# ScalarE clears each group's PSUM banks one group later in the build of a graph's matrices

## The diff under test

When ScalarE has copied group k of a unit, it now clears the banks of group k - 1, and not those of group k. It waits for the copy of group k - 1 ahead of that clear, and no longer for the copy that it has just issued. The first group of a unit is followed by no clear; the last is followed by two, the second behind a wait for its own copy.

```diff
                     act.copy(stage[half][:, :, k * GCOLS:(k + 1) * GCOLS].rearrange("p r (b j) -> p b r j", b=GROUP),
                              group_ps.rearrange("p b (r j) -> p b r j", j=WIN)).then_inc(copies_done, 1)
 
-                    act.wait_ge(copies_done, s * (4 * UGROUPS) + group + 1)
+                    if k > 0 and again(k - 1):
+                        act.wait_ge(copies_done, s * (4 * UGROUPS) + group)
+                        clear_to_loops((group - 1) % SETS * GROUP, group - 1 + SETS, s).then_inc(acc_free, 1)
                     if k == UGROUPS - 1:
+                        act.wait_ge(copies_done, s * (4 * UGROUPS) + group + 1)
                         act.sem_inc(unit_complete, 1)
-                    if again:
-                        clear_to_loops(first_bank, group + SETS, s).then_inc(acc_free, 1)
+                        if again(k):
+                            clear_to_loops(first_bank, group + SETS, s).then_inc(acc_free, 1)
+
+                def always(k):
+                    return True
...
-                            take_group(s, u4, k, ends[k - HALF], not final or k < UGROUPS - SETS)
+                            take_group(s, u4, k, ends[k - HALF], lambda k: not final or k < UGROUPS - SETS)
```

More of the change, by code:

```diff
@@ L898, in units_of @@
                             for k in range(HALF):
-                                take_group(s_of, following, k, ends[HALF + k], True)
+                                take_group(s_of, following, k, ends[HALF + k], always)
                 ends = ends_at(0, HALF)
@@ L903, in _ @@
                 for k in range(HALF):
-                    take_group(0, 0, k, ends[k], True)
+                    take_group(0, 0, k, ends[k], always)
                 with act.Fori(0, SUPERS - 1) as s:
```

## What the kernel has to compute

```python
def _spmm(src, dst, w, x, n):
    return jax.ops.segment_sum(w[:, None] * x[src], dst, num_segments=n)
...
    for W, b, g, be in ((W1, b1, g1, be1), (W2, b2, g2, be2)):
        agg = _spmm(src, dst, edge_weight, x, n)
        h = (x + agg) @ W + b
        x = jax.nn.gelu(_layer_norm(h, g, be), approximate=False)
...
        h = x @ W
        msg = h[src] * norm[:, None]
        out = jax.ops.segment_sum(msg, dst, num_segments=n_nodes)
```

## Where the time went without the edit

| what | value |
|---|---|
| median of 3 runs | 1823.51 us (1819.19 to 1825.63) |
| the profiled execution's own time | 1815.14 us |
| its span | 1813.4 us |
| PE, DVE, ACT busy over the span | 1692.1, 946.8, 569.0 us |
| the copies of line 878 | 200, mean 850 ns |
| the clears of line 822 | 200, mean 868 ns |
| the matmuls of line 2143, largest group of rows | 2400, mean 254 ns, pipelined |

### One profiled run, no edit

How to read it: one execution, slowest core, us unless ns; L and a number is a source line. 1 busy time by engine, 2 the same in 40 slices (tenths; PEclk the granted TensorE clock), 3 DMA queues, 4 the chain that set the end, 5 groups by cost and what they waited for, 6 DMA issues and landing times.

```text
span 1813.4 us, 30944 instructions
## 1 busy us (share of the span) xinstructions
PE 1692.1 (93%) x10117; PEld 1356.6 (75%) x10118; DVE 946.8 (52%) x1613; ACT 569.0 (31%) x854; POOL 187.8 (10%) x263
## 2 busy tenths in 40 slices
PE   6999999888889999999999999999999999998995
PEld 4898888887776777778777777866677777787784
DVE  7999999998873201111034434553413143345446
ACT  2135677788891000000011111144400000004442
POOL 4000000000001100000000000000000000153683
PEclk9999999999999999999999999999999999999998
DMA  4103334454459554455534434910064434434375
GB/s 98 1 23 132 134 163 191 194 215 202 196 238 362 156 160 130 141 156 149 158 114 127 125 110 127 220 72 0 18 208 152 137 108 126 144 122 132 106 244 180
DMA packets 136919, 261.73 MB, mean 144 GB/s; under 512 B 22236, under 2 KB 74735, under 8 KB 136606
## 3 DMA queue, kind: packets, MB, share of 16 engines
q1 hardware_dynamic: 116824, 237.02, 40.0%
q0 software_dynamic: 5808, 14.70, 2.2%
q10 hardware_dynamic: 14230, 9.29, 1.7%
HBM read 161.13 MB, written 108.09 MB: 148 GB/s over the span
## 4 chain that ended last, share of the span: by engine, by line
issue 55%; PE 29%; ACT 7%; DVE 4%; ACTq 1%; POOL 1%; DMA 1%; DVEq 1%; SPq 0%; POOLq 0%
PE ps L2143 11%; PE ps L2174 6%; ACT wide L878 4%; PE ps L2144 4%; ACT ps L822 3%; PE ps L2395 2%; PE ps L2379 2%; DVE act_c L1385 1%; PE ps L2042 1%; PE ps L2387 1%; ACTq L865 1%; PE ps L2371 1%; PE ps L2191 0%; PE ps L2203 0%; DVEq L1884 0%
## 5 line engine op out<-in xcount | busy, mean ns | idle before, releaser
L2174 PE MATMUL ps<-wide 128*128 128x320 f32 (+1 forms) x2000 | 534.9, 428 | 0.0
L2174 PEld LDWEIGHTS ps<-wide 128*128 128x128 f32 x2000 | 379.5, 191 | 141.8 <-ACT act_c L1001 0.3
L2143 PE MATMUL ps<-early,act_c 128*128 128x200 bf16 x2400 | 299.5, 254 | 46.7 <-ACT ps L822 28.9
L2143 PEld LDWEIGHTS ps<-early,act_c 128*128 128x128 bf16 x2400 | 222.9, 98 | 61.6 <-issue 59.9
L2174 PE MATMUL ps<-wide,act_a 128*128 128x320 f32 (+1 forms) x1000 | 264.4, 426 | 2.3 <-ACTq L910 1.7
L2174 PEld LDWEIGHTS ps<-wide,act_a 128*128 128x128 f32 x1000 | 189.8, 190 | 75.6 <-issue 3.6
L878 ACT COPY wide<-ps 128x832 f32<-128x832 f32 x200 | 169.9, 850 | 131.6 <-PE ps L2144 129.8
L822 ACT ACTIVATE ps<-wide 128x832 f32 (+1 forms) x200 | 173.4, 868 | 40.8 <-ACT wide L878 33.3
L1385 DVE TENSOR_TENSOR act_c<-act_a,pair_tab 128x3072 bf16<-128x3072 bf16 x98 | 169.8, 1752 | 21.2 <-PE ps L2144 21.2
L1513 DVE TENSOR_TENSOR wide<-ps,rows 128x1280 f32<-128x1280 f32 x10 | 14.9, 1493 | 283.5 <-PE ps L2191 283.4
L2143 PE MATMUL ps<-act_a,act_c 128*128 128x200 bf16 x1152 | 140.4, 251 | 13.5 <-issue 7.1
(11 more groups left out here) (264 smaller groups left out, 1784.0 us busy)
## 6 DMA issues: line engine op xcount, KB each, us to landing
wide<-weight_matrix SPq DMA_DIRECT2D x90, 800.0 KB, 4.5
wide<-count_matrix SPq DMA_DIRECT2D x45, 800.0 KB, 4.5
weight_matrix<-wide SPq DMA_DIRECT2D x60, 480.0 KB, 2.5
count_matrix<-wide SPq DMA_DIRECT2D x60, 480.0 KB, 2.6
weight_matrix<-wide SPq DMA_DIRECT2D x20, 560.0 KB, 2.7
count_matrix<-wide SPq DMA_DIRECT2D x20, 560.0 KB, 2.7
wide<-weight_matrix SPq DMA_DIRECT2D x20, 400.0 KB, 4.0
routed_tokens<-in_x_dram SPq DMA_DIRECT2D x2, 3072.0 KB, 28.2
```

What stands on the lines that cost most here:

```text
L2143: nc.tensor.matmul(weights, hot_parts[:, slot % PART_SLOTS, part, two, :, k], hot_key[mask_slot][:, mask_two, 0:WCOLS, k], start=False, st ...
L2174: i = nc.tensor.matmul(ps[:, 2 * sub + h, 0:n], features[:, q * QUADS + t, h * P:(h + 1) * P], moving, start=q == 0 and t == 0, stop=q == ...
```

## A guess before measuring

The prediction took ScalarE to limit, or share the limit of, the build stage's later half. It summed 9 + 2 - 4, 7 us less, to 1816.5 us, range 1806 to 1829 us.

## On the chip

Slower: a run takes 0.71% more time than it did.

The changed kernel took 1835.35 us in the median of 16 runs (1823.47 to 1837.72), the kernel before 1820.23 us in 16 runs (1815.36 to 1825.63). The ratio is 1.0071 with a 95% interval of 1.0054 to 1.0088: slower by 12.9 us (9.8 to 16.0), where 7 us less had been forecast.

The account below looks back on a forecast made before the run.

Parts of the forecast that it names:

- the limit of the later half: Later half of the build stage: ScalarE limits or shares the limit, waiting 20.0 us in 97 places between copy and clear.
- The 25.3 us: Build, 290 to 548 us: TensorE's wait for clears in the profile, taken as a sign that ScalarE limits.
- The loss of 4 us: Build, ScalarE's register loads: TensorE runs two groups ahead in place of three, 4 us of new waits over twenty units.
- One copy later: Build: each bank set comes back one copy later, so TensorE's lead over ScalarE falls from three groups to two.
- The gain of 9 + 2 us: Build: 9 us from waits saved between 290 and 490 us, 2 us in the last quarter.
- eight groups in ten: Looped part of the build: share of groups losing a 0.21 us wait, about 84 of 105 between 290 and 490 us.
- The forecast's way to the slower side: Build: lost set starves TensorE at every unit's load, 0.9 us twenty times, 18 against 11 gained, 1831 us; slower chance 0.18.
- That the groups grow smaller along the stage: Build: groups shrink, so 30 us hold 305 matmuls early but only 270 later, where VectorE has slack.
- the early part would not change: Early build: VectorE never rests while TensorE issues 305 matmuls in 30 us; ScalarE's limit was placed only in the later half.
- That what follows simply moves with the build's end: Behind the build stage: later work just shifts with the end of the build; no separate gain or loss counted.

Follow-up runs that it names:

- one that behaves as the kernel before: Kernel before with its old order, the clear's source address written ahead of the wait for the copy (compiled stream still computes it behind): 1818.66 us, ratio 0.9999.

## Review

### Why the prediction was wrong

The kernel became slower by 12.9 us and not faster by 7, because a set of PSUM banks that comes back one group later holds up TensorE's instruction stream. With that order alone, and ScalarE's wait for its own copy put back, the build ended 18.3 us later and the kernel took 1838.73 us; ScalarE's saved waits gave 5.4 us of it back, which leaves the 12.9 us that the build grew.

The forecast was a gain of 11 us against a loss of 4. Of the 19.9 us between forecast and result, 14.3 us are the loss, which was 18.3, and 5.6 us the gain, which was 5.4. Point by point:

- ScalarE was taken for the limit of the later half, or one of them, and the loss was counted only where ScalarE itself pauses. This reading failed, and it stands under both terms. The 25.3 us between 290 and 548 us that the profile shows as TensorE waiting for clears were read as just that. But of the 60.2 us that TensorE stood idle in the build, 57.3 ended right behind a read of the register table, and only 2.9 lay elsewhere; a clear that ended during such a gap is named as what ended it. The figure hardly moves whatever the kernel does: 28.8 us over the build before, 28.1 after, 29.8 with the late order and the old wait, 28.3 with ScalarE's loop written out.
- The loss of 4 us is the step that cost most: it was 18.3 us. The forecast named three groups of lead becoming two, but counted the price at ScalarE's own register load, once per unit, and as idle time of the matmuls. It acts in TensorE's instruction stream, which waits for clears (17.7 us before, 28.9 after, 42.9 with the old wait put back) and then reaches its table read with less of a lead over the matmuls. In one line of the table the read, of 2.2 us in both kernels, began 1.60 us ahead of the last matmul's end before the change and 0.76 us after it, and the idle time grew from 1.00 to 1.90 us. In the mean from 290 us on the lead was 1.28 us before, 1.09 after and 0.88 with the old wait put back. Idle time behind reads was 57.3 us before and 67.3 after.
- "One copy later" was too small as well. Each clear also waits for the next group's pairs, so that in the later part a set came back 1.6 us later in the changed kernel, and 1.9 us later with the old wait put back, where a copy takes 0.85 us.
- The gain of 9 + 2 us was mis-sized. It counted the saved wait for eight groups in ten, while all 160 waits of the looped groups went. Still, in the late order they were worth 5.4 us. With 0.16 us removed from 160 groups in the old order, 26 us of ScalarE's time, the build ended 3.1 us sooner. ScalarE was mostly waiting for its turn in a loop that TensorE and VectorE also fill.
- The forecast's way to the slower side, 18 us for the lost set against 11 gained, had the right sign, and its 18 us are close to the 18.3 measured. That is luck: it placed them at the twenty register loads, and with the late order and the old wait only 9 of the 53 waits that ended with a clear were for the set that is held back over such a load. The others are spread over the remaining groups of a unit.
- That the groups grow smaller along the stage and that the early part would not change held. With the late order in the first eight units alone the kernel took 1820.57 us against 1821.06.
- That what follows simply moves with the build's end held within the measurement: idle work at the end of the build that moved VectorE's next work by 12.9 us cost 13.3 us (8.2 to 18.4). The pair of profiles differs by 21.4 us, and about 6 us of that arise between 1200 and 1240 us, where only the profile before had the full clock. The changed kernel, the one with idle work and one that behaves as the kernel before show a mean of 0.83 there, and the other three 0.91 to 0.96. Page "TensorE: Matmul & The Clock Gate" of the Trainium skill, part 1, says that in three kernels measured the gate's ratio was 4/8 or 8/8 only; the traces agree, each record of the granted clock in them being 1.0 or 0.5, so a mean of 0.83 is about a third of the stretch at 1.2 GHz.

### What to carry to other kernels

A buffer that is freed later doesn't first show as a wait of the engine that fills it. It first eats the lead of that engine's instruction stream, and the cost appears at the next thing that the lead was covering, here a register read every 16 pairs, under the name "issue" or under that of whoever finished last. Before a consumer is made faster by having it return buffers in a later order, count what each buffer's return time does to the producer where the pieces are smallest, and count in it all that the later place waits for: sets that came back 1.9 us later in the later part cost 18.3 us over this stage, while 0.16 us sooner gained 3.1. To find out whether an engine limits a stage, take away a piece of its time without moving anything else; the share of the chain that ended last (41% for ScalarE's copies and clears) didn't tell.

### What the runs showed of the hardware

- A read of 20 registers from SBUF by TensorE's stream took 1.36 us at the least and, the first one of 4.17 us apart, up to 3.36 us. In sum over the 73 others it was 126.3 and 125.6 us in the two kernels in which ScalarE pauses between copy and clear, and 130.8 and 130.5 us in the two in which it doesn't. That the reads and ScalarE's work disturb each other is a reading of these four sums, not tested by itself.
- That longest read, the first of each kernel apart, was in the kernel after, with VectorE and ScalarE both at work:

```profile
L2132 PEldq TENSOR_LOAD <-early x1: 3357/3357/3357, 425.1 to 425.1; - x1
```

- Where TensorE had run out of matmuls during such a read, the next one started 0.37 to 0.40 us behind the read's end, in all five kernels.
- A wait for a register's value, followed by a clear whose address also comes from a register, left 0.20 us between ScalarE's copy and the clear; with constants for both it was 0.03 us, for the same work.
- After a pause of 2.60 us TensorE was granted 1.2 GHz in place of 2.4 for the matmuls that followed. Another pause in the same execution, of 2.67 us up to 477.4 us, was not followed by half clock (1.00 from 470 to 485 us), so no rule follows from the first.
